# Four graph layers on one core: where weights and first rows are made, the MLP in one series, and semaphores cleared by ranges

## The chip, the cores and the metric

The kernel runs on one core of one Trainium2 chip. The metric is device time in microseconds (us) of one execution; lower is better. The kernel before took 4118.53, 4125.69 and 4125.43 us in three runs, median 4125.43.

## The reference, cut to what matters

x is (8, 1024, 256) fp32: 8 graphs of 1024 nodes. adj is (8, 1024, 1024) int32.

```python
# layer 0: pre-norm, 8 heads, bias 0.1 * adj * adj where adj > 0, else -inf; then an MLP
nx = ln(x, ln1_g, ln1_b); q, k, v = nx @ wq + bq, nx @ wk + bk, nx @ wv + bv
x1 = x + softmax(q k^T / sqrt(32) + bias) v @ wo + bo
x = x1 + gelu(ln(x1, ln2_g, ln2_b) @ w1 + b1) @ w2 + b2          # hidden width 1024
# layers 1 and 2: one head of 256, masked softmax, then layer norm of x + out @ Wo + bo
for l in (1, 2):
    x = layer_norm(x + softmax(mask((x@Wq)(x@Wk)^T / 16)) (x@Wv) @ Wo + bo, gamma, beta)
# layer 3: 8 heads with biases, masked softmax, layer norm of x + h @ Wo + bo
```

## The kernel before

The program is one straight list for each engine, apart from one loop in the MLP. It has stages that hand over through DRAM: `multi_head_layer` (layer 0), `mlp_layer`, `single_head_layers` (layers 1 and 2 as one series of 16 graphs), `multi_head_layer` again (layer 3). Between stages nothing overlaps. A stage is a list of blocks; a block lets the five engines run their own lists, with counting semaphores between them, and ends when all are through. `Pool.clear` (L71 to L75) then has GpSimd clear every semaphore of the block, one instruction each, and a barrier of all engines follows. Layer 0 has 56 semaphores, the MLP 17, layers 1 and 2 have 28, layer 3 has 60.

Matrices are used as a high and a low part (`split_matmul`, L85 to L87: three products for one). So before each stage's real work its weights are prepared by small blocks, each with its own clear and barrier: `fill` (L258) writes the exponent -0.5; `load_all` (L144) loads matrices, bias columns, row vectors and the identity; `fold_shift` (L188 to L213) carries a shift through a matrix into a bias; `split_weights` (L110 to L127) scales the raw weights and makes their high (ScalarE) and low (VectorE) parts. For layers 1 and 2, products Wq Wk^T and Wv Wo are made first (L1257, L1269). Only then does the stage's block start and load its first rows.

In `multi_head_layer` the order of work is written out by pass `p`, from `FIRST_UNIT - 2 = -14` on. Passes -13 to -9 turn (transpose) the eight row tiles of the first graph on TensorE (L714), with ScalarE (L974) and VectorE (L822) making the two parts; layer 0 also takes moments (L222, L224), raises them to -0.5 on GpSimd (L229, L231) and norms (L236). Passes -9 to -5 make key and query blocks, the next ones values. Blocks are moved by DMA into stacks (`move`, L493). From pass 0 on each pass handles four items (one tile of 128 queries, one head). Layer 0's penalty tiles are made by GpSimd in five operations each (L576 to L587), layer 3's in one (L590); both need adj (L523).

In `mlp_layer` the first graph's rows are turned in a block of their own (`iteration(False)`), then a hardware loop `Fori` runs twice over a block of four graphs and prepares the next span's first graph at its end; after the last graph this is graph 0 again. Per graph and half (512 rows): eight hidden tiles (TensorE), Gelu (ScalarE, L1153), high and low part (VectorE, L1195, L1197), four projections, each added to its row by VectorE (L1209). VectorE takes the next graph's moments after the first half's hidden tiles and norms all its eight tiles after the fourth row.

`single_head_layers` also turns the first graph in a block of its own, clears, and then runs 16 x 8 items (steps) in a second block. Steps 120 to 127 have no next graph to prepare.

## Time and profile before

| | us |
|---|---|
| profiled execution, time | 4118.98 |
| its span | 4117.2 |
| median of three runs (lowest, highest) | 4125.43 (4118.53, 4125.69) |
| layer 0, from the start to its last VectorE instruction | 0 to 1287.9 |
| MLP, first product to last row | 1345.7 to 1739.4 |
| layers 1 and 2, first turning to last row | 1776.7 to 2851.4 |
| layer 3, first turning to last row | 2877.0 to 4110.4 |

The page gives busy time of each engine over the span, and a timeline gives each instruction with the idle time of its engine ahead of it. The gaps between the stages, seen as start and duration of the instructions on either side, are what a reader should look for; the stages themselves are dense.

### The profile page before, as it was taken

How to read it: one execution, taken by the hardware profiler on the slowest of the kernel's cores; microseconds unless marked ns; L12 is line 12 of the kernel's file. 1: busy time of each engine (PE TensorE's matmuls, PEld its weight loads, DVE VectorE, ACT ScalarE, POOL GpSimd, SP SyncE). 2: the span in 40 equal slices, each digit the busy share in tenths (PEclk: the TensorE clock that was granted, in tenths of full speed). 3: DMA queues.
4: the chain of work that ended last, by engine and by line, in shares of the span. 5: the costliest groups of instructions: out<-in, count | busy, mean ns of one | idle time of the engine just before them, and what ended most of it. 6: DMA issues, size and time to landing. Idle time of an engine off the chain costs nothing. (4 is left out here: it accounts for less than half of the span.)

```text
span 4117.2 us, 100927 instructions
## 1 busy us (share of the span) xinstructions
PE 3870.8 (94%) x39024; PEld 3364.9 (82%) x39024; DVE 3081.7 (75%) x6318; ACT 2683.7 (65%) x5110; POOL 1833.8 (45%) x1378
## 2 busy tenths in 40 slices
PE   6999999999995999879999999997899999999997
PEld 4788888888884888769989898986788888888886
DVE  4787888888884666646666666665688888888887
ACT  3898998998993222223333333332789989999996
POOL 6648548547620111146666666663232133133121
PEclk9999999999997999989999999998999999999999
DMA  4323324333321111123333333332434243333320
GB/s 130 78 72 102 101 74 104 99 82 98 89 49 52 40 44 42 58 91 102 98 94 98 94 98 94 98 89 78 118 99 103 75 111 92 92 91 94 87 78 27
DMA packets 193543, 351.15 MB, mean 85 GB/s; under 512 B 29872, under 2 KB 135088, under 8 KB 193072
## 3 DMA queue, kind: packets, MB, share of 16 engines
q1 hardware_dynamic: 191920, 341.56, 30.3%
q8 instruction: 316, 5.18, 0.5%
q10 hardware_dynamic: 1152, 3.15, 0.3%
q14 instruction: 155, 1.27, 0.1%
HBM read 202.00 MB, written 41.94 MB: 59 GB/s over the span
## 5 line engine op out<-in xcount | busy, mean ns | idle before, releaser
L790 DVE CUSTOM_DVE_ANT_0 l_probs<-l_scores,l_penalty 128x1024 f32<-128x1024 f32 x1024 | 1238.1, 1217 | 61.9 <-PE l_turned L650 41.0
L935 ACT ACTIVATE l_probs<-l_probs,l_row_min 128x1024 f32<-128x1024 f32 x1024 | 1187.1, 1159 | 64.8 <-DVE l_row_min L790 47.6
L650 PE MATMUL l_turned<-l_ident,l_probs 128*128 128x128 f32 x8192 | 1089.8, 276 | 15.5 <-DVE l_probs_t L766 8.9
L650 PEld LDWEIGHTS l_turned<-l_ident,l_probs 128*128 128x128 f32 x8192 | 922.0, 141 | 184.4 <-issue 100.0
L766 ACT COPY l_probs_t<-l_turned 128x512 f32<-128x512 f32 x1536 | 848.4, 589 | 72.1 <-PE l_turned L650 71.1
L629 PE MATMUL l_scores<-l_k_stack,l_q_stack 96*128 96x512 f32 x2048 | 704.3, 430 | 34.1 <-DVE l_row_min L790 17.0
L1418 POOL TENSOR_SCALAR l_penalty<-l_adj 128x1024 f32<-128x1024 int32 x128 | 467.4, 3652 | 290.8 <-DVE l_row_min L1587 282.9
L669 PE MATMUL l_summed<-l_probs_t,l_values 128*32 128x128 f32 x16384 | 500.3, 274 | 1.5 <-ACT l_probs_t L766 1.5
L766 DVE COPY l_probs_t<-l_turned 128x512 f32<-128x512 f32 x512 | 352.0, 688 | 185.1 <-PE l_turned L650 182.0
L229 POOL TENSOR_SCALAR l_moments<-l_moments 128x1 f32<-128x1 f32 x256 | 81.7, 319 | 907.2 <-DVE l_moments L224 906.5
L1548 ACT ACTIVATE l_probs<-l_probs,l_row_min 128x1024 f32<-128x1024 f32 x128 | 147.4, 1151 | 495.6 <-DVE l_row_min L1587 495.6
L669 PEld LDWEIGHTS l_summed<-l_probs_t,l_values 128*32 128x32 f32 x16384 | 431.6, 110 | 44.4 <-issue 42.5
L629 PEld LDWEIGHTS l_scores<-l_k_stack,l_q_stack 96*128 96x128 f32 x2048 | 320.8, 192 | 100.8 <-DVE l_row_min L790 68.4
L590 POOL TENSOR_SCALAR l_penalty<-l_penalty 128x1024 f32<-128x1024 int32 x64 | 236.7, 3698 | 275.3 <-DMA l_penalty<-adj 272.4
L85 PE MATMUL l_summed<-l_v_high,l_probs_t_high 128*128 128x256 f32 x1024 | 299.9, 293 | 0.8 <-DVE l_result L1626 0.8
L87 PE MATMUL l_summed<-l_v_high,l_probs_t_low 128*128 128x256 f32 x1024 | 289.3, 283 | 0.0
L86 PE MATMUL l_summed<-l_v_low,l_probs_t_high 128*128 128x256 f32 x1024 | 289.3, 282 | 0.0
L581 POOL TENSOR_SCALAR l_penalty<-l_penalty 128x1024 f32<-128x1024 int32 x64 | 233.8, 3653 | 5.6
L1153 ACT ACTIVATE mlp_act_full<-mlp_hidden,mlp_columns 128x512 f32<-128x512 f32 x128 | 88.1, 688 | 215.2 <-PE mlp_hidden L87 166.2
L607 POOL TENSOR_TENSOR l_rows<-l_rows,l_spreads 128x256 f32<-128x256 f32 x128 | 94.1, 735 | 292.7 <-DMA l_rows<-x 279.0
L1603 DVE TENSOR_TENSOR l_probs_t_low<-l_turned,l_probs_t_high 128x512 fp32r<-128x512 f32 x256 | 163.9, 682 | 65.9 <-ACT l_probs_t_high L1562 65.9
L85 PE MATMUL l_scores<-l_xt_high,l_q_high 128*128 128x512 f32 x512 | 203.6, 398 | 3.9 <-PEq L75 3.9
(207 smaller groups left out, 7954.0 us busy)
## 6 DMA issues: line engine op xcount, KB each, us to landing
l_penalty<-adj SPq DMA_DIRECT2D x128, 512.0 KB, 3.7
l_adj<-adj SPq DMA_DIRECT2D x128, 512.0 KB, 3.8
l_k_stack<-l_part_high SPq DMA_DIRECT2D x256, 128.0 KB, 2.4
l_q_stack<-l_part_high SPq DMA_DIRECT2D x240, 128.0 KB, 2.4
l_k_stack<-l_part_low SPq DMA_DIRECT2D x128, 128.0 KB, 2.4
l_x_in<-after SPq DMA_DIRECT2D x16, 1024.0 KB, 6.8
after<-l_result SPq DMA_DIRECT2D x128, 128.0 KB, 3.8
l_q_stack<-l_part_low SPq DMA_DIRECT2D x120, 128.0 KB, 2.4
```

The costliest lines, as they stand in the source:

```text
L85: nc.tensor.matmul(out, lhs_high, rhs_high, start=start, stop=False)
L86: nc.tensor.matmul(out, lhs_high, rhs_low, start=False, stop=False)
L87: return nc.tensor.matmul(out, lhs_low, rhs_high, start=False, stop=stop)
L581: nc.gpsimd.tensor_scalar(penalty[:, t, :], adj, 1.0, 1.0, ALU.min, ALU.subtract).then_inc(s_absent, 1)
L590: nc.gpsimd.tensor_scalar(penalty[:, t, :], adj, 0.0, PENALTY, ALU.is_equal, ALU.mult).then_inc(s_penalty, 1)
L629: op = nc.tensor.matmul(scores[item % 2][:, n * BANK:(n + 1) * BANK], q_stack[0:STACK, head, tile * P:(tile + 1) * P], k_stack[0:STACK, he ...
L650: op = nc.tensor.transpose(turned[half % 2][:, j * P:(j + 1) * P], probs[:, item % RING, k * P:(k + 1) * P], ident[:])
L669: op = nc.tensor.matmul(summed[j * HEAD_DIM:(j + 1) * HEAD_DIM, :], values[:, value_slot(g, rest // TILES), k, j * HEAD_DIM:(j + 1) * HEAD ...
L766: copy(probs_t[:, item % P_SLOTS, k:k + 4, :].rearrange("p k q -> p (k q)"), turned[half % 2][:]).then_inc(sem, 1)
L790: nc.vector.tensor_tensor_reduce(out=probs[:, item % RING, :], in0=scores[item % 2][:], in1=penalty[:, tile, :], scale=1.0, scalar=3.0e38, ...
L935: nc.scalar.activation(probs[:, item % RING, :], probs[:, item % RING, :], ACT.Exp, bias=row_min[:, head:head + 1], scale=-1.0, accum_out= ...
L1418: nc.gpsimd.tensor_scalar(penalty[:, item % 2, :], adj_sb[:, item % 2, :], 0.0, PENALTY, ALU.is_equal, ALU.mult).then_inc(s_penalty, 1)
```

## The change

- `Pool.clear` gives GpSimd one clear for each run of neighbouring semaphore numbers.
- `fill`, `load_all`, `fold_shift` and `split_weights` are gone with their blocks. Identity, exponent, the eight-tile row buffer `x_in`, the part buffers and the MLP's columns live in `Shared` for the whole kernel.
- Layer 0 loads its weights in its own block from ScalarE's queue (columns, first two matrices, last two, row vector) beside its rows and adj from SP. ScalarE makes the high parts ahead of its passes; VectorE the low parts at the ends of passes -12 to -9; TensorE folds in passes -12 to -10 and -4.
- At pass 124 layer 0's SP loads w1, the MLP's columns, the first rows, w2 and b2 (3.2 MB).
- The MLP is one block over eight graphs. It has no loop and no preparing of graph 0 at the end. Its weights' parts are made beside the first graph's turning. The norm of the next graph is split: four tiles after the second row, four after the third. After the stores of graph 5, SP issues the loads of layers 1 and 2 (two matrix packs and two sets of row vectors) and of their first rows, ahead of graph 7's rows; the folded products are made in the last graph's turning slots.
- Layers 1 and 2 keep their two blocks. At step 121 SP loads layer 3's weights and its first rows; ScalarE and VectorE make the parts in steps 123 to 126, TensorE folds the value bias in step 123.
- Layer 3 starts with its weights and its first rows in place.

```diff
     def clear(self):
-        for s in self.sems:
-            self.nc.gpsimd.sem_clear(s)
+        numbers = sorted(s.num for s in self.sems)
+        first = numbers[0]
+        for n, following in zip(numbers, [*numbers[1:], None]):
+            if following != n + 1:
+                self.nc.gpsimd.sem_clear(range(first, n + 1))
+                first = following
         self.nc.all_engine_barrier()
...
+                def load_coming():            # layer 0, SP
+                    for j in range(GROUP):
+                        for which in ("k", "q"):
+                            sp.wait_ge(s_moved[which][j], 16 * MOVES * BATCH * GROUPS)
+                    sp.wait_ge(s_side, index["turn", tiles - 1] + 1)
+                    for i in range(OUT_RING):
+                        sp.wait_ge(s_out[i], 16 * (TILES // OUT_RING))
+                    for destination, source in coming:
+                        sp.dma_start(destination, source, allow_slow_non_contiguous=True).then_inc(s_coming, 16)
...
+                    if pre_norm and 0 <= p - FIRST_UNIT < 3:        # TensorE
+                        fold(p - FIRST_UNIT)
+                    if pre_norm and p == FIRST_UNIT + TILES:
+                        fold_values()
...
+                    if pre_norm and 0 <= p - FIRST_UNIT < 4:        # VectorE, end of the pass
+                        low_weights(p - FIRST_UNIT)
+                    if pre_norm and p == FIRST_UNIT + 2:
+                        add_folded()
...
+                if pre_norm:                                        # ScalarE, ahead of its passes
+                    nc.scalar.dma_start(weights.columns[:], column(packed["columns"]),
+                                        allow_slow_non_contiguous=True).then_inc(s_columns, 16)
+                    for part, sem in enumerate((s_raw_first, s_raw_second)):
+                        pair = slice(2 * DIM_TILES * part, 2 * DIM_TILES * (part + 1))
+                        nc.scalar.dma_start(raw_all[:, pair, :], matrices(packed["matrices"])[:, pair, :]
+                                            ).then_inc(sem, 16)
...
+                    for n, name in enumerate("kqvo"):
+                        act.wait_ge(s_raw_first if n < 2 else s_raw_second, 16)
+                        if name == "o":
+                            nc.scalar.copy(high[name][:], raw[name]).then_inc(s_w_high, 1)
+                            continue
+                        for k in range(DIM_TILES):
+                            op = nc.scalar.mul(high[name][:, k, :], raw[name][:, k, :],
+                                               (gain_q if name == "q" else gain)[:, k:k + 1])
+                        op.then_inc(s_w_high, 1)
...
+                    if h == BATCH - 2:                              # MLP, SP
+                        for layer, w in enumerate(single_packs):
+                            sp.dma_start(single_raw[layer][:], matrices(w["matrices"])).then_inc(s_single, 16)
+                            sp.dma_start(single.spreads[layer][:].rearrange("p v n -> p (v n)"),
+                                         spread(w["spreads"])).then_inc(s_single, 16)
+                        sp.wait_ge(s_w_low, DIM_TILES)
+                        sp.dma_start(shared.place(shared.part_high, F32, DIM), view(out_dram, 0)
+                                     ).then_inc(s_coming, 16)
...
-        iteration(None, 0, False)
-        m.clear()
-        with nc.Fori(0, BATCH // SPAN) as span:
-            iteration([span * SPAN + g for g in range(SPAN)], (span * SPAN + SPAN) % BATCH, True)
-            m.clear()
...
+                        ahead = n == 0 and g + 1 < BATCH            # MLP, VectorE
+                        if ahead:
+                            take_moments(g + 1)
+                        for j in range(ROWS):
...
                             nc.vector.tensor_tensor(row, projected[i % 3][:], row, ALU.add).then_inc(s_sum, 1)
+                            if ahead and j in (1, 2):
+                                norm(g + 1, range(TILES)[4 * (j - 1):4 * j])
...
+            load_step = TILES * (ROUNDS - 1) + 1 if attend else None    # layers 1 and 2
+            make_steps = range(load_step + 2, load_step + 2 + len(coming_raw)) if attend else range(0)
...
+                        if attend and step == make_steps[0]:        # TensorE, end of step 123
+                            pe.wait_ge(s_spread_v, 1)
+                            pe.wait_ge(s_side_free, UNITS * len(prepared))
+                            for k in range(DIM_TILES):
+                                op = nc.tensor.matmul(side[:, 0:DIM], coming.spread_v[:, k, :],
+                                                      coming_raw["o"][:, k, :],
+                                                      start=(k == 0), stop=(k == DIM_TILES - 1))
+                            op.then_inc(s_folded_v, 1)
```

## Rows read from the trace of the kernel before

**Rows 1.** The page: the span, and busy time (share) and instructions of each engine.
```profile
span 4117.2 us, 100927 instructions
PE 3870.8 (94%) x39024; PEld 3364.9 (82%) x39024; DVE 3081.7 (75%) x6318; ACT 2683.7 (65%) x5110; POOL 1833.8 (45%) x1378
```
**Rows 2.** Timeline, 0 to 38: start, duration, engine, line, operation, [idle before <-releaser].
```profile
1.63 0.44 SPq L144 DMA_DIRECT2D l_columns<-L_columns  x1
...
9.20 5.25 PE L208 MATMUL l_fold_col<-l_columns,l_prep_raw 128*128 128x1 f32 x24 [9.20 <-PEq L75]
...
26.63 4.08 SPq L509 DMA_DIRECT2D l_x_in<-x  x8
28.66 0.43 DVE L222 BATCH_NORM_STATS2 l_stats<-l_x_in 128x6 f32<-128x256 f32 x1 [2.83 <-DMA l_x_in<-x]
...
32.01 0.42 DVE L822 TENSOR_TENSOR l_xt_low<-l_side,l_xt_high 128x256 fp32r<-128x256 f32 x1
...
37.78 1.05 POOL L576 TENSOR_SCALAR l_edge<-l_penalty 128x1024 f32<-128x1024 int32 x1
```
**Rows 3.** Timeline, 100 to 127: VectorE's longest wait for GpSimd, GpSimd's last busy stretch.
```profile
101.59 0.41 DVE L236 TENSOR_SCALAR l_x_in<-l_x_in,l_moments 128x256 f32<-128x256 f32 x1 [5.63 <-POOL l_moments L231]
...
126.15 0.59 POOL L231 TENSOR_TENSOR l_moments<-l_moments,l_exponent 128x1 f32<-128x1 f32 x1
```
**Rows 4.** Timeline, 1287 to 1346: from layer 0 to the MLP's first product.
```profile
1287.47 0.42 DVE L878 TENSOR_TENSOR l_rows<-l_rows,l_side 128x256 f32<-128x256 f32 x1 [1.80 <-PE l_side L87]
1294.34 0.39 SPq L144 DMA_DIRECT2D mlp_columns<-MLP_columns  x1
...
1304.61 6.96 PE L208 MATMUL mlp_fold_col<-mlp_columns,mlp_prep_raw 128*128 128x1 f32 x32 [17.17 <-PEq L75]
...
1328.19 0.43 DVE L222 BATCH_NORM_STATS2 mlp_stats<-mlp_x 128x6 f32<-128x256 f32 x1 [7.12 <-DMA mlp_x<-attended]
...
1345.72 0.76 PE L85 MATMUL mlp_hidden<-mlp_xt_high,mlp_w_high 128*128 128x512 f32 x1 [3.25 <-PEq L75]
```
**Rows 5.** Groups by form (busy, mean | idle before, releasers) over the MLP; timeline at 1518.
```profile
L85 PE MATMUL mlp_hidden<-mlp_xt_high,mlp_w_high 128*128 128x512 f32 x256 | 102.6, 401 | 24.0 <-ACT mlp_act_full L1153 12.7 <-issue 8.0 <-PEq L75 3.2
...
1517.87 0.96 DVE L1195 CAST mlp_act_high<-mlp_act_full 128x512 fp32r<-128x512 f32 x1
...
1520.80 0.50 PE L85 MATMUL mlp_hidden<-mlp_xt_high,mlp_w_high 128*128 128x512 f32 x1 [1.59 <-ACT mlp_act_full L1153]
```
**Rows 6.** Timeline, 1540 to 1552: TensorE's first product after the MLP's loop boundary.
```profile
1546.02 0.80 PE L85 MATMUL mlp_hidden<-mlp_xt_high,mlp_w_high 128*128 128x512 f32 x1 [8.02 <-issue]
```
**Rows 7.** Timeline, 1738 to 1800: from the MLP to layer 1.
```profile
1738.94 0.43 DVE L1209 TENSOR_TENSOR mlp_x<-mlp_projected,mlp_x 128x256 f32<-128x256 f32 x1 [1.42 <-PE mlp_projected L87]
...
1743.25 1.03 SPq L144 DMA_DIRECT2D l_prep_raw<-L_matrices  x2
...
1755.53 8.62 PE L1257 MATMUL l_prep_product<-l_prep_raw 128*128 128x256 f32 x32 [16.63 <-PEq L75]
...
1776.70 0.69 PE L1454 MATMUL l_scores<-l_ident,l_x_in 128*128 128x128 f32 x2 [12.54 <-DMA l_x_in<-after]
...
1795.83 0.69 DVE L1573 TENSOR_TENSOR l_v_low<-l_scores,l_v_high 128x512 fp32r<-128x512 f32 x1 [0.74 <-ACT l_v_high L1543]
1799.03 0.80 SPq L1365 DMA_DIRECT2D l_adj<-adj  x2
```
**Rows 8.** Timeline, 2850 to 2883: from layer 2 to layer 3.
```profile
2850.93 0.48 DVE L246 SCALAR_TENSOR_TENSOR l_result<-l_result,l_moments,l_spreads 128x256 f32<-128x256 f32 x1 [0.77 <-POOL l_moments L231]
...
2856.73 0.38 SPq L144 DMA_DIRECT2D l_columns<-L_columns  x1
...
2877.00 0.69 PE L714 MATMUL l_side<-l_ident,l_x_in 128*128 128x128 f32 x2 [9.54 <-DMA l_x_in<-after]
...
2878.66 4.09 SPq L523 DMA_DIRECT2D l_penalty<-adj  x8
```
**Rows 9.** Timeline, the end: the last engine instruction of the span.
```profile
4109.93 0.48 DVE L246 SCALAR_TENSOR_TENSOR l_rows<-l_rows,l_moments,l_spreads 128x256 f32<-128x256 f32 x1 [0.77 <-POOL l_moments L231]
```

More of the change, by code:

```diff
@@ L366, in multi_head_layer @@
+        part_high, part_low = shared.part_high, shared.part_low
+        high, low, spreads = weights.high, weights.low, weights.spreads
+        bias_q, bias_k, bias_v = (weights.column(i) for i in range(3))
         bias_o = spreads[:, 0, :]
-        exponent = m.sb("exponent", [P, 1])
-        fill(nc, exponent[:], -0.5, tag + "_exponent")
-        if not pre_norm:
+        if pre_norm:
+            gain, shift = weights.column(3), weights.column(4)
+            gain_q = m.sb("gain_q", [P, DIM_TILES])
+        else:
@@ L1213, in mlp_layer @@
[L1213 to L1228 removed]
+                    for i in tiles:
+                        center_and_scale(nc, normed[:, i, :], x_sb[h % 2][:, i, :],
+                                         moments[:, i, :]).then_inc(s_normed, 1)
```

761 lines of the change are left out of this document (411 added, 350 removed).

## The prediction

> **What bounds the kernel now.** The page first: TensorE is busy 94% of the span, 3870.8 of 4117.2 us [rows 1], so at most 246 us can come from its idle time as long as its own work stays. Then the timeline, read only where one stage hands to the next; the reader is to subtract the end of the last VectorE instruction before an edge from the start of the first useful one behind it. At the start the first row is loaded at 26.63 and its moments are taken at 28.66 [rows 2]. Layer 0 ends at 1287.89 (start plus duration) and the MLP's first product starts at 1345.72: 57.8 us [rows 4]. The MLP ends at 1739.37, and the first turning of layer 1 starts at 1776.70: 37.3 us [rows 7]. Layer 2 ends at 2851.41, the first turning of layer 3 starts at 2877.00: 25.6 us [rows 8]. The first row at 26.63 and these three gaps are 147 us, in which engines only prepare weights and first rows. Within the MLP the groups by form show TensorE idle 24.0 us ahead of hidden products: 12.7 in eight waits for Gelu, 8.0 at the loop's boundary and 3.2 at the stage's first block [rows 5].
>
> **Price of a semaphore.** The edge behind layer 0 lasts 1294.34 - 1287.89 = 6.45 us up to the next DMA, with 56 clears; the one behind the MLP 1743.25 - 1739.37 = 3.88 with 17 [rows 4, 7]. So a clear costs 2.57 / 39 = 0.066 us, and what stays of an edge (last store landing, barrier) is 6.45 - 3.7 = 2.75. The end checks this: 4117.2 - 4110.41 = 6.8 with 60 clears, so 2.8 stays [rows 9, 1]. No row shows a clear of a range. Bounds: it is one cheap instruction (189 clears of the blocks that stay, 12.5 us, all go), or it costs as much as the single ones. I take one instruction, since it replaces an instruction each.
>
> **Part by part** (against the profiled execution, 4119.0 us; it is 6.4 below the median of the runs shown, near the lowest).
>
> 1. Start. Rows and adj are now loaded at once, the weights from ScalarE's queue. VectorE reaches the low part of the first turned tile only when ScalarE, which makes all high parts first, has turned to it. All weights (1.2 MB) were in by 9.20 [rows 2]; now 1 MB of rows lands between them, so I put the second pair at 10 (8.5 to 14, the upper end at the 0.21 MB/us that 1.2 MB in 5.6 us gives). Two v parts and the o part by ScalarE, about 1.4, and 0.4 for the first tile: 11.8, where it was 32.01. From there GpSimd started its first penalty 5.8 later (37.78) [rows 2]; low parts of k on VectorE (0.9) and folding on TensorE (24 small products took 5.25, two thirds of them beside the wait for ScalarE) make it 7.3, so 19.1. GpSimd is then busy without a break until 126.7, and VectorE waits for it up to 5.63 us at a time [rows 2, 3]: the start of GpSimd's penalties sets the end of this stretch, so the shift carries through. Gain 18.5 (13 to 21).
> The Trainium skill has a rule against this step: DMAs issued from different engines run on the same 16 DMA engines and interleave, so a second issuing queue only saves issue time ("DMA: Bandwidth & Descriptors", Issuing engines are not separate DMA queues). By it the weights get no bandwidth of their own, which is the 10 instead of some 7 taken above; with separate bandwidth the gain would be 21.5.
>
> 2. Layer 0 to MLP. 57.8 becomes 2.75 of edge plus the chain of the first graph. That chain was 1345.72 - 1328.19 = 17.5, of which 17 x 0.066 + 0.7 = 1.8 was the clear and barrier between the two blocks. The low part of w1 (2.3 on VectorE) lies beside GpSimd's power, the 6.96 of folding on TensorE beside moments and norm, and the low part of w2 beside the first hidden products; I add 0.4. 2.75 + 15.7 + 0.4 = 18.9, gain 38.9 (35 to 41). Loading 3.2 MB at pass 124 delays rows of the last graph by less than a pass (9.3 us): 0, and if that cover is gone some 3.
>
> 3. Loop boundary: 8.02 idle [rows 6] plus nine hidden products at the 1.2 GHz level behind it, 0.2 us each: 9.8. TensorE waited here for nothing shown, 4.8 us longer than the 3.25 at the stage's first block [rows 4]. All of it goes, since no block ends there.
> The skill says that a taken branch out of the fetched window forces a fetch before the engine goes on ("Runtime: NRT & Kernel Launch", Instruction fetch mechanics); the longer wait agrees, and the same page says straight code is prefetched, which bears on the last rival.
>
> 4. Norm split. VectorE normed eight tiles in one go (5.2 us), so its first cast came at 1517.87 and TensorE stood 1.59 at 1520.80 [rows 5]. Now four tiles fall in the idle time ahead of row 3 and four ahead of row 4; counting from GpSimd's power, the cast comes 2.2 us earlier, which is more than 1.59. Gain 12 of 12.7 (0 to 12.7).
>
> 5. Graph 7's rows. SP issues 2.8 MB of weights and 1 MB of rows ahead of them. Here two matrix packs and two sets of vectors took 12.3 us from issue to use (1743.25 to 1755.53) [rows 7]. 4.8 MB at that rate land 17 to 20 us into graph 6, VectorE wants them at 12.5, and TensorE can go on until it needs the first row's sum, some 2.5 later: a stall of 3 (0 to 7).
>
> 6. Products in the last turning slots: 8.62 at the 1.2 GHz level [rows 7], 4.3 at the 2.4 GHz level, less 1.9 for the turnings of graph 0 that go: loss 2.4 (1.9 to 6.7).
>
> 7. MLP to layer 1: 37.3 becomes 2.75 + 0.3; gain 34.3 (33 to 34.5). GpSimd's penalties and row sums (13) still fit in the 20 us of side work.
>
> 8. Clear between the two blocks of layers 1 and 2: 1799.03 - 1796.52 = 2.5 [rows 7], of which 28 x 0.066 = 1.85 goes.
>
> 9. Layer 3's weights in steps 123 to 126. ScalarE and VectorE have room (2.4 and 3.5 us in four steps). TensorE waits at the end of step 123 for VectorE's spread, behind all of VectorE's step, and holds back the next score: about 2.2, and 1.1 for the product. Loss 3.3 (1 to 6).
>
> 10. Layer 2 to 3: turning starts 3.0 instead of 25.6 behind the last row, adj is issued 2.85 instead of 27.25 behind it [rows 8]. The first score needs both: gain 22.6 to 24.4, I take 23.5.
>
> 11. End: 60 clears, 3.9.
>
> Sum: 18.5 + 38.9 + 9.8 + 12 - 3 - 2.4 + 34.3 + 1.85 - 3.3 + 23.5 + 3.9 = 134. 4119 - 134 = 3985 us.
>
> **Rivals.**
> - Ranges cost as much as single clears. For it: no row shows one. Against: fewer instructions. The new blocks have 228 semaphores, 15.0 us: 4000.
> - The MLP keeps its stall. GpSimd adds the bias to the rows while VectorE norms, and the cast there already took 0.96 instead of 0.43 [rows 5]; both halves of the norm stretch, row 3 and 4 are late, and the 12 of step 4 stay; graph 7 costs 7. 4119 - 118 = 4001.
> - Slower than before: TensorE's instructions. The MLP's 2304 products of four loop graphs become straight code of eight. If instruction supply held each back, it would have to be by more than 134 / 2304 = 0.058 us, half the 0.115 spacing of the 256-column products, to make it slower; at 0.08 it gives 4169. Against: all other stages are straight code, with TensorE busy 94% [rows 1], and the loop's body of four graphs shows only the 1.6 us stalls.
>
> **How the numbers follow.** Forecast 0.72, clears 0.10, MLP stall 0.14, instructions 0.02, the last 0.02 for a mishap that I don't see. All terms at their good ends give 3970; the start, the MLP edge, the norm and graph 7 at their bad ends together give 4009, and the first two rivals lie inside. Range 3968 to 4012. Runs here spread by 0.17%, so 0.2% (8 us) is what a measurement tells from no change; every case but the slow one is beyond it: faster 0.97, same 0.01, slower 0.02.
>
> **What would show it.** The first GpSimd penalty operation near 19 (over 25: step 1 wrong). Last VectorE of layer 0 to first hidden product near 19. No idle of 1.59 ahead of hidden products, none of 8. TensorE idle some 3 in graph 6's first projections, 0 if the load is quicker than I think. Edge of 3 us ahead of layer 1 and layer 3; about 2.8 from the last VectorE instruction to the end of the span, and 6.8 if ranges cost what single clears do. The forecast is wrong if a stage between edges changes its pace by more than 5 us.

## The result: 3995.1 us, 0.969 of before

The changed kernel takes 3995.09 us (median of 4 runs, 3994.60 to 3997.69), the kernel before beside it 4123.66 (4 runs, 4118.53 to 4125.69). The ratio is 0.9691, 95% interval 0.9675 to 0.9708. Forecast were 3985 us and a range of 3968 to 4012. The profiled execution took 3994.6 us, 124.4 less than the 4119.0 on which the forecast's sum of 134 was made. The sign and the size came out. Of the four large terms three came out within 1.7 us and the fourth, layer 2 to 3, was 2.8 larger than forecast; of the small ones, graph 7's rows, the products beside them and layer 3's weights cost more, the norm split gave more, and one loss wasn't in the forecast at all. Some of these cancel. One run of the kernel before beside the first four experiments (4408.44 us) and one of an experiment (5829.88 us) were slow ones, at a lower granted clock, and are left out of all medians here.

The page of the changed kernel, which answers to [rows 1]: TensorE has nearly the same busy time, 3864.2 against 3870.8 us, in a span that is 124.7 us shorter. So 118.1 of the 124.7 us are idle time of TensorE, where the prediction looked for all of it.

```profile
span 3992.5 us, 99953 instructions
PE 3864.2 (97%) x39008; PEld 3368.9 (84%) x39008; DVE 3062.9 (77%) x6268; ACT 2681.3 (67%) x5110; POOL 1823.4 (46%) x1365
```

The timeline of the changed kernel at the edges (start, duration, engine, line, operation, idle before and its releaser). The rows answer in order to [rows 2], [rows 4], [rows 7], [rows 8] and [rows 9]:

```profile
10.18 0.60 ACT L984 CAST l_wo_high<-l_probs 128x512 fp32r<-128x512 f32 x1
...
11.18 0.66 PE L642 MATMUL l_side<-shared_ident,shared_x_in 128*128 128x128 f32 x2 [11.18 <-DMA shared_ident<-ident]
...
12.28 0.42 DVE L779 TENSOR_TENSOR l_xt_low<-l_side,l_xt_high 128x256 fp32r<-128x256 f32 x1 [3.00 <-ACT l_xt_high L969]
...
18.68 1.04 POOL L491 TENSOR_SCALAR l_edge<-l_penalty 128x1024 f32<-128x1024 int32 x1
...
1269.06 0.42 DVE L835 TENSOR_TENSOR l_rows<-l_rows,l_side 128x256 f32<-128x256 f32 x1 [1.80 <-PE l_side L90]
1272.48 0.43 DVE L115 BATCH_NORM_STATS2 mlp_stats<-shared_x_in 128x6 f32<-128x256 f32 x1 [3.00 <-PEq L78]
...
1276.90 1.20 POOL L122 TENSOR_SCALAR mlp_moments<-mlp_moments 128x8 f32<-128x8 f32 x1 [8.69 <-DVE mlp_moments L117]
1278.18 2.53 POOL L124 TENSOR_TENSOR mlp_moments<-mlp_moments,shared_exponent 128x8 f32<-128x8 f32 x1
...
1290.12 0.77 PE L88 MATMUL mlp_hidden<-mlp_xt_high,mlp_w_high 128*128 128x512 f32 x1 [1.49 <-DVE mlp_xt_low L1235]
...
1675.82 0.42 DVE L1291 TENSOR_TENSOR mlp_x<-mlp_projected,mlp_x 128x256 f32<-128x256 f32 x1 [1.56 <-PE mlp_projected L90]
1678.90 1.28 PE L1509 MATMUL l_scores<-shared_ident,shared_part_high 128*128 128x128 f32 x10 [3.11 <-PEq L78]
...
2757.33 0.48 DVE L139 SCALAR_TENSOR_TENSOR l_result<-l_result,l_moments,l_spreads 128x256 f32<-128x256 f32 x1 [0.77 <-POOL l_moments L124]
2760.54 0.66 PE L642 MATMUL l_side<-shared_ident,shared_x_in 128*128 128x128 f32 x2 [5.70 <-PEq L78]
...
3989.02 0.49 DVE L139 SCALAR_TENSOR_TENSOR l_rows<-l_rows,l_moments,l_spreads 128x256 f32<-128x256 f32 x1 [0.77 <-POOL l_moments L124]
```

Read them in pairs: the end of VectorE's last instruction of a stage against the start of the first useful one behind it. Layer 0 ends at 1269.48, the next block starts 3.0 later; the MLP ends at 1676.24 and layer 1 turns its first rows 2.7 later (37.3 before); layer 2 ends at 2757.81 and layer 3 turns 2.7 later (25.6 before); from the last VectorE instruction to the span's end it is 3.0 (6.8 before). Taken between such rows, the whole span divides as follows (us; the last column adds up the forecast's steps that lie in the stretch). Rounding leaves 0.1 in places:

| stretch | before | changed | gain | forecast |
|---|---|---|---|---|
| start to the end of layer 0 | 1287.9 | 1269.5 | 18.4 | 18.5 |
| to the MLP's first hidden product | 57.8 | 20.6 | 37.2 | 38.9 |
| MLP, to its last VectorE instruction | 393.6 | 386.1 | 7.5 | 16.4 |
| to layer 1's first turning | 37.3 | 2.7 | 34.7 | 34.3 |
| side work, to layer 1's first row minimum | 27.0 | 22.2 | 4.8 | 1.9 |
| layers 1 and 2 | 1047.7 | 1056.8 | -9.0 | -3.3 |
| to layer 3's first row minimum | 53.2 | 26.9 | 26.3 | 23.5 |
| layer 3 | 1205.8 | 1204.8 | 1.0 | 0 |
| end | 6.8 | 3.0 | 3.8 | 3.9 |
| sum | 4117.2 | 3992.5 | 124.7 | 134.1 |

The miss of 9.4 is the MLP (8.9), layers 1 and 2 (5.7) and the first edge (1.7), less what came unforeseen at the starts of layers 1 and 3 and in layer 3 (6.7); the other rows make up the rest. The experiments go for these, and for the rivals.

Layer 0's own length can't be used to tell runs apart: in eleven profiled executions, the changed kernel's and ten of the experiments' with the same layer 0, it ended between 1265.2 and 1271.7. Where no edit touches them, the MLP took 386.1 to 386.9 in these executions, layers 1 and 2 took 1055.7 to 1058.5 and layer 3 1203.2 to 1206.8, so the 1.0 of the table's layer 3 is no gain. So below the stretches that an edit touches are compared, and the whole times only beside them. Medians of the kernel before ran from 4118.2 to 4123.7 over the chips and hours, so a ratio to the kernel before is the better measure of a whole time; its interval is some 7 us to either side.

### The profile page after: what moved, and what is told of

It is laid out like the page before. It is cut to its first block and busy times, and to the rows that moved or that the text cites. A ratio compares the mean times of both kernels' runs of the same rounds, so it can differ in the third digit from the quotient of the medians.

```text
span 3992.5 us, 99953 instructions
## 1 busy us (share of the span) xinstructions
PE 3864.2 (97%) x39008; PEld 3368.9 (84%) x39008; DVE 3062.9 (77%) x6268; ACT 2681.3 (67%) x5110; POOL 1823.4 (46%) x1365
## 5 line engine op out<-in xcount | busy, mean ns | idle before, releaser
L572 PE MATMUL l_turned<-shared_ident,l_probs 128*128 128x128 f32 x8192 | 1088.5, 275 | 15.1 <-DVE l_probs_t L721 7.9
L572 PEld LDWEIGHTS l_turned<-shared_ident,l_probs 128*128 128x128 f32 x8192 | 921.5, 141 | 183.1 <-issue 99.6
L551 PE MATMUL l_scores<-l_k_stack,l_q_stack 96*128 96x512 f32 x2048 | 704.1, 431 | 28.8 <-DVE l_row_min L745 14.7
L1473 POOL TENSOR_SCALAR l_penalty<-shared_part_low 128x1024 f32<-128x1024 int32 x128 | 467.6, 3653 | 364.9 <-DVE l_row_min L1661 286.0
L1205 ACT ACTIVATE mlp_act_full<-mlp_hidden,shared_mlp_columns 128x512 f32<-128x512 f32 x128 | 88.3, 690 | 203.6 <-PE mlp_hidden L90 202.1
```

Source lines behind the costliest of these rows:

```text
L551: op = nc.tensor.matmul(scores[item % 2][:, n * BANK:(n + 1) * BANK], q_stack[0:STACK, head, tile * P:(tile + 1) * P], k_stack[0:STACK, he ...
L572: op = nc.tensor.transpose(turned[half % 2][:, j * P:(j + 1) * P], probs[:, item % RING, k * P:(k + 1) * P], ident[:])
L1473: nc.gpsimd.tensor_scalar(penalty[:, item % 2, :], adj_sb[:, item % 2, :], 0.0, PENALTY, ALU.is_equal, ALU.mult).then_inc(s_penalty, 1)
```

## Experiments

### Is a clear by ranges cheap?

The changed kernel with `for s in self.sems: self.nc.gpsimd.sem_clear(s)` in Pool.clear.

> The changed kernel, but each block clears its semaphores one by one as before. The forecast's price is 0.066 us a semaphore; 228 of them make 15.0 us: 4010, with 2.8 to 3.0 + 60 x 0.066 = 6.9 us from the last VectorE instruction to the end of the span. Rival (a range costs what its semaphores cost one by one): no difference, 3995 and 3.0.

4012.63 us (4010.27 to 4013.82), ratio 0.9740 (0.9723 to 0.9758), beside a kernel before of 4118.2: 17.5 more than the changed kernel, 20 by the ratios. The timeline of this kernel at the first edge and at the end:

```profile
1264.77 0.42 DVE L831 TENSOR_TENSOR l_rows<-l_rows,l_side 128x256 f32<-128x256 f32 x1 [1.80 <-PE l_side L86]
1272.83 0.43 DVE L111 BATCH_NORM_STATS2 mlp_stats<-shared_x_in 128x6 f32<-128x256 f32 x1 [7.64 <-PEq L74]
...
4001.11 0.48 DVE L135 SCALAR_TENSOR_TENSOR l_rows<-l_rows,l_moments,l_spreads 128x256 f32<-128x256 f32 x1 [0.77 <-POOL l_moments L120]
```

The edge is 7.64 instead of 3.00, and 4008.4 - 4001.59 = 6.8 us stand at the end instead of 3.0. The first rival falls: behind layer 0 the trace has 72 single clears from 1267.4 to 1272.4, 0.07 us apart, and in the changed kernel one clear in their place. The five edges grow by 4.6, 1.5, 3.6, 2.6 and 3.8 us, 16.1 in all; of the 3.6 ahead of layer 1's first row minimum 2.3 is the clear, and the rest goes to scores that run slower behind the longer pause. Without that rest it is 14.8, so the price of 0.066, which gave 15.0, holds.

### The MLP: graph 7's rows

```diff
                     if h:
                         sp.dma_start(x_sb[h % 2][:], view(x_dram, h)).then_inc(s_x[h % 2], 16)
+                        if h == BATCH - 1:
+                            for layer, w in enumerate(single_packs):
+                                sp.dma_start(single_raw[layer][:], matrices(w["matrices"])).then_inc(s_single, 16)
...
-                    if h == BATCH - 2:
-                        for layer, w in enumerate(single_packs):
-                            sp.dma_start(single_raw[layer][:], matrices(w["matrices"])).then_inc(s_single, 16)
...
```

> The changed kernel with one order turned round: SP issues the rows of graph 7 ahead of the single layers' weights and not behind them. In the changed kernel the first Gelu of graph 7 comes 52.1 us behind that of graph 6, where all graphs before take 46.57, and VectorE waits 5.9 us for the rows. Theory (the rows sit behind 3 MB in the transfers): the spacing falls to 46.6, the kernel to 3995.1 - 5.5 = 3989.6. Rival (it is the 3 MB themselves, which slow graph 6 whatever the order): the spacing stays at 50 or more and the time within 2 us of 3995. Second rival: the weights now come late for the products of graph 7's second half, the last graph (50.75 from its first Gelu to the last VectorE instruction) grows by what the rows gain.

3992.16 us (3987.76 to 3994.32), span 3985.7. The ratio, 0.9691, is the changed kernel's, so the whole time doesn't show the gain and the stretches have to. What SP had issued ahead of the rows shows in the table of waits (engine, line <- releaser: us in total, times, longest). The changed kernel, from graph 6's first Gelu to graph 7's:

```profile
DVE mlp_stats L115 <- DMA mlp_x<-attended: 5.9, 1, 5.9
...
PE mlp_projected L88 <- DVE shared_x_in L1291: 3.9, 1, 3.9
```

With the rows first neither line is there, and the first Gelus stand 46.57 apart from graph 1 to graph 7, where the changed kernel has 52.10 between the last two. The MLP takes 380.4 instead of 386.1: the price was 5.5 to 5.7, inside the forecast's 0 to 7, above its 3. The weights, now issued last, delay nothing: the last graph keeps its 50.76 from its first Gelu to the last VectorE instruction. In other executions with the changed kernel's order the wait was between 5.3 and 6.9, so the price itself varies by more than a microsecond.

### The MLP: what the norm split gives

```diff
-                            if ahead and j in (1, 2):
-                                norm(g + 1, range(TILES)[4 * (j - 1):4 * j])
+                            if ahead and j == 3:
+                                norm(g + 1, range(TILES))
```

> The changed kernel with VectorE's norm of the next graph again in one piece behind row 3, all else as changed. In the changed kernel a graph takes 46.57 us with TensorE never idle, and its 256-column products stand 0.1215 us apart (0.1162 before the change). Theory A (the split removes a stall of 1.6 and straight code makes the products slower by itself): the stall comes back on top of the slower products, 48.2 us a graph, seven of them, +11 us: 4006. Theory B (the products are slower only because TensorE now runs into what the split norm does beside it): the products return to 0.116, a graph to 47.6, +7 us: 4002. Rival (the split gives nothing, the gain a graph comes from the straight code): 46.6 and 3995.

4007.33 us (4004.97 to 4012.43), +12.2 (15 by the ratios); 48.50 us a graph. TensorE's groups by form (out<-in, count | busy, mean ns | idle before) over one graph of this kernel:

```profile
L90 PE MATMUL mlp_projected<-mlp_w_high,mlp_act_low 128*128 128x256 f32 x64 | 18.1, 283 | 0.0
L89 PE MATMUL mlp_projected<-mlp_w_low,mlp_act_high 128*128 128x256 f32 x64 | 18.1, 283 | 0.0
L88 PE MATMUL mlp_hidden<-mlp_xt_high,mlp_w_high 128*128 128x512 f32 x33 | 13.0, 393 | 1.6 <-ACT mlp_act_full L1205 1.6
```

The stall of 1.6 is back, and the products of 256 columns stay at the changed kernel's 283 ns instead of the 277 of before. Of theory A the first half held: the split gives 1.93 us a graph, a little more than the stall itself. The MLP takes 400.6 instead of 386.1, 14.4 more, 0.9 of it in a longer wait for graph 7's rows. The split isn't what slows the products; whether straight code does is for the next run.

### The MLP: is it the straight code?

The kernel before with `SPAN = 8` instead of 4, so that the loop has one pass.

> The kernel before with one edit: the loop of the MLP over two times four graphs is one pass over eight, so that all its code is straight. Theory (straight code takes the loop's boundary away, 9.8 to 10.7 us, and makes the 256-column products slower by 0.005 us, 0.6 us a graph, 4.8 in all): 4123.7 - 5.5 = 4118, products 0.1215 apart, 48.2 us a graph. Rival (straight code costs the products nothing, what slows them in the changed kernel is something else): 4123.7 - 10 = 4113.5, products 0.116 apart, 47.6 a graph.

4105.87 us (4103.05 to 4109.46), ratio 0.9967 (0.9954 to 0.9980) to its own kernel before. Across the old boundary the first Gelus stand 47.73 apart instead of 57.31, so 9.6 us go, and the spacings of the later graphs keep 47.6 to 47.8; the time fell by 12.3, with 8 to 19 in its interval. The 256-column products stand 0.116 apart as before the change. My theory fell: straight code costs TensorE's products nothing here, and the third rival has no remnant. The loop's 9.8 was right. The run takes away the jump and, with it, the clear and barrier that stood in the loop; their shares stay open.

### The MLP: where the operands lie

What was left of the MLP's tiles was their place in memory. The list of allocations of the two kernels gives, in bytes a partition modulo 1024: the weights w1 and w2 at 640 before and 768 in the changed kernel, turned rows and activations at 960 and at 0.

```diff
+        m.sb("room_first", [P, 224])
         w1_high, w1_low = (m.sb(f"w1_{s}", [P, DIM_TILES, HIDDEN], F32R) for s in ("high", "low"))
...
+        m.sb("room_second", [P, 16])
         xt_high, xt_low = (m.sb(f"xt_{s}", [P, 2, DIM_TILES, SEQ], F32R) for s in ("high", "low"))
```

> The changed kernel, with two unused pieces of room in the MLP's memory (896 bytes a partition ahead of w1, 64 more ahead of the turned rows), by which the weights and the activations lie at the same places within 1024 bytes as in the kernel before (640 and 960; in the changed kernel 768 and 0). In the changed kernel the 256-column products stand 0.1215 us apart, before 0.1162, and neither the straight code nor the norm split makes that difference. Theory (it is where the operands lie): 0.116 again, a graph 46.1 instead of 46.57, 3.8 us in all, 3991.3. Rival (it is something else that the change brought into the stage): 0.1215 stays, 46.57 a graph and 3995.

TensorE's groups over one graph; first the changed kernel:

```profile
L90 PE MATMUL mlp_projected<-mlp_w_high,mlp_act_low 128*128 128x256 f32 x65 | 18.4, 283 | 0.0
L89 PE MATMUL mlp_projected<-mlp_w_low,mlp_act_high 128*128 128x256 f32 x64 | 18.1, 283 | 0.0
L88 PE MATMUL mlp_hidden<-mlp_xt_high,mlp_w_high 128*128 128x512 f32 x32 | 12.5, 390 | 0.0
```

then the one with the room:

```profile
L89 PE MATMUL mlp_projected<-mlp_w_low,mlp_act_high 128*128 128x256 f32 x64 | 17.7, 277 | 0.0
L90 PE MATMUL mlp_projected<-mlp_w_high,mlp_act_low 128*128 128x256 f32 x64 | 17.7, 277 | 0.0
```

277 ns again, 0.116 us apart, and a graph takes 45.73 us instead of 46.57: 0.85 each, more than the 0.47 that I had worked out from the cadence of before. The whole MLP is only 4.7 shorter, because the wait for graph 7's rows was 7.0 here and 5.5 in the changed kernel; the time, 3993.54 (three runs), doesn't resolve it. Theory held: same instructions, same order, other addresses: what moves the pace is where the operands lie. The room moves all of the stage's tiles, and the last experiment below asks which of them count.

### The MLP: the four products in graph 7

```diff
-                    for r in range(DIM_TILES):
-                        for c in range(DIM_TILES):
-                            op = nc.tensor.matmul(turned[i % 2][:, r * DIM:(r + 1) * DIM],
-                                                  left[:, c, r * P:(r + 1) * P], right[:, c, :],
-                                                  start=(c == 0), stop=(c == DIM_TILES - 1))
+                    for j in range(4):
+                        op = nc.tensor.transpose(turned[i % 2][:, j * P:(j + 1) * P],
+                                                 left[:, j % 2, j // 2 * P:(j // 2 + 1) * P], ident[:])
```

> The changed kernel, but the four products of the single layers' weights in graph 7 (32 matmuls of 256 columns, 7.6 us of TensorE) are left out, and four turnings of parts of the same weights stand in their place (16 of 128 columns, 1.9 us); the single layers then work with weights that are not the reference's. Theory (the products are TensorE's time on the path and the forecast mis-sized them, by taking 8.62 us as the price at 1.2 GHz and half of it at 2.4): the last graph, 50.75 us from its first Gelu to the last VectorE instruction, becomes 45.3, the kernel 3989.7. Rival (the forecast's 2.4 is right and the rest of the last graph is VectorE's or ScalarE's single parts): 48.3 and 3992.7.

3989.21 us (3987.05 to 3996.55); the MLP takes 380.7 instead of 386.1, so the products cost 5.4 more than the turnings in their place, not 2.4. In the changed kernel each of the four groups of eight is 1.89 us long at a granted clock of 1.00:

```profile
1657.23 1.89 PE L1117 MATMUL mlp_turned<-mlp_single_raw 128*128 128x256 f32 x8
```

The forecast had taken the 8.62 us of [rows 7] to be at the 1.2 GHz level throughout. The windows of the kernel before over that very instruction group say otherwise (us, TensorE busy and count, weight loads, VectorE, ScalarE, GpSimd, granted clock, DMA share, GB/s):

```profile
1755.53:1757.50 1.97, 1.97 (x5) 1.62 (x6) 0.00 (x0) 0.00 (x0) 0.00 (x0) 0.50 0.02 8
1757.50:1759.50 2.00, 2.00 (x9) 1.69 (x8) 0.85 (x2) 0.00 (x0) 0.00 (x0) 0.74 0.00 0
1759.50:1761.50 2.00, 2.00 (x11) 1.77 (x10) 0.85 (x2) 0.00 (x0) 0.00 (x0) 1.00 0.00 0
1761.50:1764.15 2.65, 2.65 (x13) 1.99 (x11) 1.27 (x3) 0.00 (x0) 0.00 (x0) 1.00 0.00 0
```

The first seven of the 32 products start 0.43 us apart and more, from the eighth on they start 0.216 apart, and 0.216 is the spacing in the changed kernel too. So most of the group ran at full clock already, and half of 8.62 was a number that no row supported: four times 1.89, less the 1.9 of the turnings, is 5.7, near the 5.4.

### Layers 1 and 2: the making of layer 3's weights

The sums of items (VectorE L1700) stand 6.5 to 6.6 us apart in both kernels from item 118 to item 121. In the changed kernel item 122's comes 12.44 behind it and the next four each 0.6 to 0.9 late. VectorE and TensorE there:

```profile
2713.61 0.51 DVE L134 SCALAR_TENSOR_TENSOR l_result<-l_result,l_moments,l_spreads 128x256 f32<-128x256 f32 x1
2714.04 0.28 DVE L1711 COPY l_spread_v<-l_columns 128x256 f32<-128x256 f32 x1
2714.24 0.15 DVE L1714 TENSOR_SCALAR l_columns<-l_columns 128x2 f32<-128x2 f32 x1
2714.31 0.68 DVE L1720 SCALAR_TENSOR_TENSOR l_wk_low<-shared_part_high,l_wk_high 128x512 fp32r<-128x512 f32 x1
2714.37 1.78 PE L1591 MATMUL l_side<-shared_part_high,l_spread_v 128*128 128x256 f32 x4 [3.38 <-DVE l_spread_v L1711]
...
2719.91 0.69 DVE L1661 CUSTOM_DVE_ANT_0 l_probs<-l_scores,l_penalty 128x512 f32<-128x512 f32 x1 [4.93 <-PE l_scores L90]
```

TensorE stands 3.4 us for the spread, takes 1.8 for the products (at a granted clock of 0.59; it was 1.00 before TensorE stopped), and only then makes the next score, for which VectorE waits 4.9. Two edits, the second on top of the first:

```diff
-                        if attend and step == make_steps[0]:
+                        if attend and step == steps - 2:
 
                             pe.wait_ge(s_spread_v, 1)
...
+                        if attend and step == steps - 1:
+                            bias_o = coming.spreads[:, 0, :]
+                            dve.wait_ge(s_folded_v, 1)
+                            nc.vector.tensor_tensor(bias_o, bias_o, side[:, 0:DIM], ALU.add
+                                                    ).then_inc(s_bias_o, 1)
```

> The changed kernel, with TensorE's four products for layer 3's output bias moved out of step 123 of layers 1 and 2 to the step before the last, and VectorE's addition of them to the last step; the spread and the four low parts stay at the ends of VectorE's steps 123 to 126. In the changed kernel the sum of item 122 comes 12.44 us behind that of item 121, where 6.52 is the rule, and the four behind it each take 0.6 to 0.9 more: 9.0 us in all. Theory (TensorE stands 3.4 us at the end of step 123 until VectorE has made the spread, and then 1.8 for the products, before it may begin the next score): the 12.44 becomes 7.5, as VectorE's own 1.03 us (spread, query bias, low part) still stands ahead of the next row minimum; gain 4.9 us, 3990.2. Rival (the wait is for ScalarE's high parts or the loads, not for the products): 12.4 stays and so does the time.

3990.24 us (3986.38 to 3995.47); layers 1 and 2 take 1052.0 instead of 1056.8, 4.8 less. Item 122's sum comes 7.42 behind item 121's, as the theory had it (7.5), and the four products take 1.03 at full clock in their new place.

```diff
                         for unit in units_of(step, 0):
                             side_low(*unit)
+                        if attend and step == make_steps[0]:
+                            dve.wait_ge(s_coming, 16 * COMING_LOADS)
+                            nc.vector.tensor_copy(coming.spread_v[:],
+                                                  coming_v.unsqueeze(2).to_broadcast([P, DIM_TILES, P])
+                                                  ).then_inc(s_spread_v, 1)
...
+                        if step - 1 in make_steps:
+                            n = step - 1 - make_steps[0]
+                            name = "kqvo"[n]
+                            dve.wait_ge(s_w_high, n + 1)
...
```

> As the run with the products for layer 3's bias moved to the last steps, and in addition VectorE makes the spread, the query bias and the four low parts right behind a row minimum (the low parts one step later), where it waits 1.78 us for ScalarE in every step, and not at a step's end. Theory (VectorE's end of a step is on the path: the next row minimum stands right behind it): all of the 9.0 us of the changed kernel goes but for some 0.5, each step 6.52 again, 3995.1 - 8.5 = 3986.6. Rival (VectorE has the room that the forecast gave it, and the 0.6 to 0.9 a step are ScalarE's copies of 0.62 at a step's end): steps 124 to 127 stay 0.6 to 0.9 longer, 3990. Second rival: the products in the last step but one delay the last rows by their 1.8 us.

3985.43 us (3985.06 to 3988.41); layers 1 and 2 take 1048.4, 8.4 less than in the changed kernel and 0.7 more than before the change. The timeline of this kernel shows the same low part in another place:

```profile
2712.89 0.69 DVE L1682 SCALAR_TENSOR_TENSOR l_wk_low<-shared_part_high,l_wk_high 128x512 fp32r<-128x512 f32 x1
2714.76 1.29 DVE L1691 TENSOR_TENSOR l_probs_t_low<-l_turned,l_probs_t_high 128x512 fp32r<-128x512 f32 x2 [1.18 <-ACT l_probs_t_high L1626]
```

It sits in the wait for ScalarE, of which 1.18 of 1.78 is left, and the sums of items 122 to 125 stand 6.52 to 6.55 apart again. Both theories held, the rivals fell, and ScalarE's copies at a step's end cost nothing that shows.

### The first edge: GpSimd beside VectorE

The edge of layer 0 was forecast at 18.9 and is 20.6. GpSimd's power of the moments takes 1.20 + 2.53 us in the rows above, beside VectorE's low part of w1; before the change it took 0.26 + 1.68, with VectorE idle.

```diff
-                for k in range(DIM_TILES):
-                    dve.wait_ge(s_w_high, k + 1)
-                    nc.vector.scalar_tensor_tensor(w1_low[:, k, :], raw_1[:, k, :], gain[:, k:k + 1],
...
                 for k in range(TURNS):
                     turned_to_low(0, k)
+                    if k in (1, 2):
+                        w = k - 1
+                        dve.wait_ge(s_w_high, w + 1)
+                        nc.vector.scalar_tensor_tensor(w1_low[:, w, :], raw_1[:, w, :], gain[:, w:w + 1],
...
```

> The changed kernel, with VectorE's low part of w1 (2.45 us) moved from between the first moments and the first norm of the MLP to its two waits between the low parts of the turned rows. In the changed kernel GpSimd's power of the first graph takes 1.20 + 2.53 us beside that work, 0.26 + 1.68 before the change where VectorE was idle, and the first hidden product comes 20.6 us behind layer 0 where 18.9 was forecast. Theory (GpSimd is slowed by VectorE's work beside it, and norm waits for GpSimd): the power takes 1.9 again, norm starts 1.8 earlier, and as not all of the 2.45 fits in waits of 1.3 the first hidden product comes 0.7 to 1.5 earlier. Rival (GpSimd's power is slow for another reason): 3.7 stays and the first hidden product comes no earlier, or later by what of the 2.45 no longer fits.

The timeline of this kernel:

```profile
1277.05 0.26 POOL L122 TENSOR_SCALAR mlp_moments<-mlp_moments 128x8 f32<-128x8 f32 x1 [8.02 <-DVE mlp_moments L117]
1277.39 1.67 POOL L124 TENSOR_TENSOR mlp_moments<-mlp_moments,shared_exponent 128x8 f32<-128x8 f32 x1
...
1289.42 0.77 PE L88 MATMUL mlp_hidden<-mlp_xt_high,mlp_w_high 128*128 128x512 f32 x1 [2.43 <-DVE mlp_xt_low L1235]
```

The power takes 1.93 again and the edge is 19.8 instead of 20.6; the time, 3994.96 us, can't show 0.8. The other 0.9 of the forecast's miss of 1.7 stays: the low part of w1 now stands between the low parts of the turned rows, and the first product waits 2.43 for the last of these instead of 1.49. The Trainium skill says that a VectorE instruction with two inputs in SBUF contends with a GpSimd instruction that reads SBUF ("SBUF — State Buffer", Who interferes with whom). The low part has two such inputs, and the two rows above agree, with 1.93 us against 3.73 beside it.

### The start: the identity

The load of the identity matrix moved ahead of the first eight rows.

> The changed kernel, with the identity matrix loaded ahead of the first eight rows and not behind them. In the changed kernel TensorE's first turning waits for that load until 11.18, VectorE's first low part of a turned row starts at 12.28 and GpSimd's first penalty at 18.68. ScalarE makes the high parts of all four weights first and is done at 10.78. Theory (the two ends lie side by side, ScalarE is the next): the first low part comes 0.9 earlier, the first penalty at 17.8, and the time falls by no more than 1. Rival (the identity was alone in the way): GpSimd's first penalty at 16 or earlier, some 3 us of gain.

3994.88 us (3992.49 to 3998.22). VectorE's first low part starts at 11.00 instead of 12.28, GpSimd's first penalty at 17.80 instead of 18.68, layer 0 ends at 1269.20 instead of 1269.48. The theory held for the positions; the time can't show so little. TensorE's wait of 11.18 in the rows above looks large, but ScalarE is done with the weights only at 10.78, so of the first penalty's time less than a microsecond hung on it.

### All of it at once

> The changed kernel with four things at once: graph 7's rows issued ahead of the single layers' weights, the making of layer 3's weights put into VectorE's waits, its products into the last step but one, and VectorE's low part of w1 behind the norm. If they add up: 5.5 + 8.4 + 0.8 = 14.7, 3995.1 - 14.7 = 3980.4. Rival (layer 3 or layer 1 take some of it back, as the TensorE's idle stretch ahead of them or the transfers move): 3984 or more.

3977.38 us (5 runs, 3976.10 to 3979.88), ratio 0.9651 (0.9637 to 0.9664): the four add up, 17.7 below the changed kernel (16.5 by the ratios) where 14.7 were worked out, and the interval lies below the changed kernel's. MLP 380.8, layers 1 and 2 1048.1, first edge 19.8.

> The four things at once, and 64 unused bytes a partition ahead of the MLP's turned rows and activations. These then lie 64 bytes past a multiple of 1024 (before the change 960, in the changed kernel 0), the weights at 768 as in the changed kernel (before 640). Both pieces of room together brought the 256-column products from 0.1215 to 0.116 us and a graph from 46.57 to 45.73. Theory A (what counts is the place of the turned rows and activations, or how far they lie from the weights, 320 bytes here as before the change, 256 in the changed kernel): 0.116 and 45.73 with the 64 bytes alone, 3977.4 - 6.8 = 3970.6. Theory B (the place of the weights counts): 0.1215 and 46.57 stay, 3977.

3977.90 us (5 runs, 3977.08 to 3978.55), ratio 0.9658 (0.9645 to 0.9671): the same within the intervals. A graph takes 46.15 us, half-way between 46.57 and 45.73; the 256-column products stand 0.1174 apart, but the 512-column ones went from 0.227 to 0.231. The MLP is 377.5 instead of 380.8. Neither theory fits. The weights lie where they do in the changed kernel and the pace moved, so the place of the turned rows and activations counts, and not in one direction for both forms. Their distance to the weights is 320 bytes here as in the kernel with both pieces of room, at another pace, so that alone isn't the rule. Whether the place of the weights counts by itself no run shows, and which rule of addresses stands behind it stays open.

## Why the prediction was right, and where it was not

1. **Start, 18.5: right.** 18.4 in the profiled execution, first low part at 12.28 (11.8 forecast), first penalty at 18.68 (19.1). One caution: executions of one code end layer 0 up to 6.5 us apart, so a hit on the tenth is luck. Two errors cancel in it as well: the second pair of weights landed at 8.73, not 10, and ScalarE was done at 10.78, but then it stood 1.1 us for the first turned tile, which waited for the identity; the forecast had no such wait. The rule on issuing queues, which the prediction cites from the Trainium skill, was not put to a test, since no run loads the weights from SP's queue. In the trace the loads of both queues land by turns (rows 6.17, weights 6.40, rows 8.30, weights 8.73).
2. **First edge, 38.9: 37.2, in its range.** "The low part of w1 (2.3 on VectorE) lies beside GpSimd's power" was the step that failed: it lies beside it, and slows it by 1.8 us, of which moving it gave back 0.8 at the edge.
3. **Loop boundary, 9.8: right**, 9.6 when done alone. Whether it was the jump or the clear and barrier there, the run doesn't tell.
4. **Norm split, 12 of 12.7: right mechanism, low.** 1.93 us a graph, 13.5 for the seven graphs that have a norm in them now and 15.4 by the same price for eight: above the range's end of 12.7, which was the stall alone. The MLP-stall rival falls with it.
5. **Graph 7's rows, 3: 5.5**, in its range of 0 to 7. They landed 17.3 us behind graph 6's first Gelu, inside the 17 to 20; VectorE wanted them a microsecond earlier than taken (it waited 5.9), and TensorE then stood 3.9 in one piece.
6. **Products in the last slots, 2.4: 5.4.** Right mechanism, mis-sized term: the price was halved for a clock that had been full for most of the group, as the windows show. The range's upper end of 6.7 held it.
7. **MLP to layer 1, 34.3: right**, 34.7.
8. **Clear between the blocks of layer 1, 1.85: right**, and too narrow a look. From the end of the side work to the first row minimum it was 7.2 us and is 3.9: 3.3 less. TensorE is idle 2.2 us there instead of 3.9, and its first score products, which before ran at the 1.2 GHz level at 0.63 us each, now take 0.39. I had asked what the shorter gap saves, not at which clock TensorE comes out of it. This isn't sure to come: in the kernel with the making hidden, the same code came out of 2.4 us of idle at full clock, fell to the 1.2 GHz level 1.5 us later, and needed 5.3 us instead of 3.9. The other 1.5 of the table's 4.8 is in the side work itself, 18.3 instead of 19.8 us. It took 16.7 to 19.7 in executions of the same code, and its length goes with the clock granted over it: 16.7 at 1.00, 17.5 to 18.3 at 0.90 to 0.91, 18.7 at 0.82, 19.7 at 0.77, and before the change 19.8 at 0.77. So it is no gain to count on either.
9. **Layer 3's weights in steps 123 to 126, 3.3: 9.0, outside the 1 to 6.** The failed sentence is "ScalarE and VectorE have room". Over a step VectorE has; at the step's end, where the work was put, the next row minimum stands right behind it. TensorE's stop was 3.4 + 1.8 where I had 2.2 + 1.1. The 1.1 is the price at full clock (1.03 in the run with the products moved); behind 3.4 us of idle the granted clock was 0.59.
10. **Layer 2 to 3, 23.5: 26.3**, above its range of 22.6 to 24.4. Other executions of the new edge took up to 28.6 and the straight kernel before 52.5, so the gain lies between 24 and 26.5. The turning starts 2.7 instead of 25.6 behind the last row, as forecast; the rest is behind it. The windows from the first turning to the first row minimum show it; first before, then changed:

```profile
2877.00:2904.62 27.62, 19.73 (x90) 14.92 (x90) 9.11 (x16) 5.73 (x12) 21.20 (x6) 0.75 1.02 310
```

```profile
2760.54:2784.71 24.17, 18.50 (x90) 14.51 (x90) 9.12 (x17) 5.73 (x12) 19.11 (x6) 0.78 0.99 309
```

The stretch is 3.45 shorter, and TensorE's 90 instructions, at a granted clock of 0.78 instead of 0.75, take only 18.5 us instead of 19.7. What the first score waits for in both is the landing of the first low part of the query stack:

```profile
2903.39 1.19 PE L629 MATMUL l_scores<-l_k_stack,l_q_stack 96*128 96x512 f32 x2 [6.59 <-DMA l_q_stack<-l_part_low]
```

```profile
2783.48 1.19 PE L551 MATMUL l_scores<-l_k_stack,l_q_stack 96*128 96x512 f32 x2 [4.56 <-DMA l_q_stack<-shared_part_low]
```

Counted from the first turning, that transfer was issued at 17.0 and landed 9.2 later before, and was issued at 15.9 and landed 7.0 later in the changed kernel: 1.2 of the 3.45 lies ahead of its issue, 2.3 in the transfer. "The first score needs both" looked at turned rows and adj, and left out the stacks that are loaded behind them. The last adj tile lands at 16.0 before and at 13.8 now, so the DMA engines have less in front of the stacks; that this makes the transfer shorter is argued and not shown. The clock doesn't decide the stretch: in executions of the new edge it took 24.2 to 25.6 at granted clocks from 0.83 up and 24.0 to 25.8 at 0.78 and below.

11. **End, 3.9: right**, 3.8.

Not in the forecast at all: the MLP's operands came to lie elsewhere. That is the 4.7 by which the MLP got shorter with the room, and the 1.5 by which the wait for the rows was longer beside it, 6.2 in all. The MLP's account closes with it, to within the microsecond by which that wait varies: loop 9.6 and split 15.4 gained (eight graphs at 1.93; the eighth, the norm of graph 0 after the last graph, is taken to be like the others), placement 6.2, rows 5.7, products 5.4 lost, which makes 7.7 where 7.5 were measured.

The forecast had named a sign of being wrong, a stage that changes its pace by more than 5 us. Two did: the MLP by its placement, and layers 1 and 2, which lost 9.0 where 3.3 were forecast. That the total fell in the range all the same, 10 us from the forecast, owes something to luck: 6.7 us of unforeseen shortening, most of it at stretches that vary from one execution to the next, stand against 16 of unforeseen loss. The range's own sums are slightly off too: the good ends add up to 3973, not 3970, and the bad ends to 4010, not 4009.

Of the rivals, the clears and the stall were refuted on the chip; the third, TensorE's instruction supply, too, since the kernel before with eight straight graphs has the old spacing. That straight code is fetched ahead (the Trainium skill, "Runtime: NRT & Kernel Launch", Instruction fetch mechanics) agrees with this.

## What to carry to other kernels

- Cost moved work at the place in the engine's order where it is put, not by the engine's share over a step: an engine with 1.8 us of idle time in its middle has none at its end if the next instruction of the chain stands there. All the repairs here only moved instructions to another place in an order.
- Before scaling a duration by the clock, read the granted clock over just that duration. And where a gap gets shorter, ask at what clock TensorE comes out of it: at layer 1 that gave 1.5 us for which nothing was done, in ten of eleven executions.
- When allocations change, compare the pace of untouched inner loops. Here 6 ns more for each 256-column product made a graph 0.84 us longer, 6.7 us over eight graphs.

## What I had not expected of the hardware

- With the same instructions in the same order, the 256-column products stand 0.1215, 0.1174 or 0.1160 us apart, and the 512-column ones 0.227, 0.231 or 0.229, by where the tiles lie in SBUF (changed kernel; 64 bytes of room, beside four edits that left 0.1215 and 0.227 as they were; 896 and 64 bytes). No rule was found.
- GpSimd's tiny operations (8 elements a partition) go from 0.26 to 1.20 and from 1.68 to 2.53 us beside two VectorE instructions with two inputs in SBUF, 2.45 us together.
- The edges of the changed kernel are 2.7 to 3.0 us whichever block ends, against 4.2 to 7.6 with single clears. A single clear lasts 0.044 us, the six range clears, of up to 72 semaphores, 0.16 to 0.42.
